# One written-out stream of steps for all four batches, with self attention tiles in rising order

## The chip, the cores and the metric

The kernel runs on one core of a Trainium2 chip. The time is the device time of one launch in microseconds. Weights and inputs come from HBM and the result goes back there.

## What is computed

x is (4, 1024, 256) in fp32, the context (4, 154, 256). Per batch there is a cross attention with 16 heads of 16, then a layer norm, then a block with causal self attention and a mixture of eight experts of which each token uses the best one:

```python
q, k, v = heads(x @ Wq.T + bq), heads(ctx @ Wk.T + bk), heads(ctx @ Wv.T + bv)
x = layernorm(x + softmax(q @ k.T / 4) @ v @ Wo.T + bo)
h = rmsnorm(x); q, k, v = h @ Wq + bq, h @ Wk + bk, h @ Wv + bv   # 16 query, 4 key heads
q, k = rmsnorm(rope(q)), rmsnorm(rope(k))
o = causal_softmax(q @ k.T / 4) @ v
x = x + (o * sigmoid(o @ Wg + bg)) @ Wo + bo
h2 = rmsnorm(x); e = argmax(h2 @ Wr + br)
out = x + expert_e(h2)       # W1[e]: 256 to 1024, gated, W2[e]: 512 to 256
```

## The kernel before

A batch is eight tiles of 128 tokens. The work falls into three stages: attention for all batches, routing (one-hot sums that give each token its place among the experts' tiles), and 39 expert tiles in a loop. Only the first stage is changed.

The attention stage is a list of steps, each a tuple of kind, number and tile. All five engines go through the same list and issue what is theirs of each step, so the list is the order of every engine's queue:
- "x" (x_step, r = 0 to 18) is cross attention, layer norm, projection, rope and key preparation of one tile. r = 3 splits q into bf16 parts on VectorE and SP issues its DMA transpose (into Qx). r = 4 to 6 are score rows for the maximum (L772), r = 7 transposes the shifts (L777), r = 8 copies them into Qx (L1168), r = 13 and 14 are the layer norm, r = 15 the normed row (DVE L1190) and its transpose on PE (L718), r = 17 the projections' reading, r = 18 the key parts and their DMA transpose into Kst. "key" (three per tile, L825 twice and L829) are the cross scores.
- "ctx" (r = 0 to 5) are keys and values of the context of a batch: r = 0 the projections on PE (L733 to L740), r = 1 their reading on VectorE, r = 2 and 4 transposes on PE (L749), r = 3 and 5 their reading into Kx (DVE L1134).
- "scores" and "values" (L845, L862) are one pair of query tile and key tile, in two halves. The exponentials (ACT L998) stand between them, and for the pair on the diagonal, which comes first in its tile, a mask on GpSimd (POOL L647). "prep" splits the queries of a tile, "flush" copies the sums out of ps_o, "tail" (r = 0 to 7) is everything from the division to the logits: r = 4 makes base and lets SP store it, r = 5 h2, r = 7 the logits.

Steps are put into slots: slot s holds what the table of starts gives for s, and inside a slot the table RANK sorts. A cross tile k starts at slot 5k and is spread over 22 slots by X_AT. The list is made three times:
- the prologue (51 slots) has only cross attention of batch 0,
- the body, a hardware loop of three passes (51 slots each), has self attention of batch b and cross attention of batch b + 1,
- the epilogue has only self attention of batch 3.

In a section with self attention, pairs run one per slot from slot 2 to slot 37, with query tiles in the order TILE_ORDER:

```python
TILE_ORDER = (5, 0, 7, 2, 6, 1, 4, 3)
X_START = (0, 5, 10, 15, 20, 25, 30, 35)
SLOTS = 51
```

The late steps of tiles 6 and 7 (slots over 50) are carried into the next section as "late". Because a section starts with tile 5, cross attention of the whole batch is nearly done before it. Values of the next batch are kept in Va_next; the step "swap" copies them to Va at a section's start. In the loop, addresses and semaphore values depend on the loop's register.

PSUM results are handed out in turns: two of 1024 words (ps_u: scores, keys, ctx) and three of 512 (ps_m, everything else); PE waits until the one before in its turn was read. SP's queue holds every DMA: transposes, rows of x for the batch after next, stores of base and h2, the even experts of W1 at the start of the epilogue (L526), one expert's b12 in each tail of the epilogue (L569), the odd W1 and W2 at the end.

## Time and profile before

| | |
|---|---|
| runs | 1336.64, 1343.03, 1346.98 us; median 1343.03 |
| profiled execution | 1340.17 us |
| its span, first to last instruction | 1338.4 us |
| mean granted TensorE clock | 0.888 |
| PE, VectorE, ScalarE, GpSimd busy | 1070.2, 790.7, 557.0, 461.9 us |

All durations that are read from the trace belong to the profiled execution. Its span is 1.8 us shorter than its own time; what lies around the span is not in the trace. Many buffers of the attention stage lie in the rooms of W1, W2 and b12, which are loaded late; the profile and the order call all of them W or b (q_tok, Qx, x rows, xn and so on). E are the exponentials. A granted clock of 1 is 2.4 GHz on TensorE, 0.5 is 1.2 GHz.

### The profile page before, as it was taken

The page shows a single profiled execution, that of the slowest core. Times are in us where ns is not written, and L with a number is a line of the kernel's source. Part 1 is how long each engine was busy: PE and PEld are TensorE (multiplying, and loading weights), DVE is VectorE, ACT ScalarE, POOL GpSimd, SP SyncE. Part 2 cuts the span into 40 slices and gives each one's busy share as a digit, 9 for nine tenths or more (in the row PEclk, how much of TensorE's full clock was granted, in tenths as well). Part 3 has the DMA queues.
Part 4 walks back from the last instruction along what each step waited for, and adds up shares of the span by engine and source line. Part 5 has one row for each costly group of instructions (what it writes and reads, how often), then busy time and mean ns, then how long its engine had stood idle before and what let it go on. Part 6 is the DMA issues. An engine that isn't in the chain of part 4 may idle for free. (4 is left out here: it accounts for less than half of the span.)

```text
span 1338.4 us, 25407 instructions
## 1 busy us (share of the span) xinstructions
PE 1070.2 (80%) x6994; PEld 597.0 (45%) x6995; DVE 790.7 (59%) x2093; ACT 557.0 (42%) x849; POOL 461.9 (35%) x626
## 2 busy tenths in 40 slices
PE   3756658888887698888668988875999749999996
PEld 2544533444445344444443544443233326666664
DVE  3687767467766756776756567766333354444442
ACT  0222225555543265656225565642677412222221
POOL 3144343143342423343333143533311113443442
PEclk8778778899987799999878899987999859999998
DMA  6112113123211233231213223224235362222221
GB/s 185 43 40 32 45 29 68 44 56 69 49 44 37 40 59 68 64 71 41 41 35 68 52 49 68 57 55 158 40 90 128 123 235 60 69 67 71 64 69 36
DMA packets 186724, 90.92 MB, mean 68 GB/s; under 512 B 157616, under 2 KB 179632, under 8 KB 186576
## 3 DMA queue, kind: packets, MB, share of 16 engines
q1 hardware_dynamic: 181616, 74.14, 23.1%
q0 software_dynamic: 4992, 15.34, 3.8%
q8 instruction: 60, 0.98, 0.3%
q14 instruction: 56, 0.46, 0.1%
HBM read 37.94 MB, written 13.76 MB: 39 GB/s over the span
## 5 line engine op out<-in xcount | busy, mean ns | idle before, releaser
L998 ACT ACTIVATE E<-ps_u 128x1024 f32<-128x1024 f32 (+1 forms) x384 | 369.3, 989 | 318.4 <-PE ps_u L845 176.2
L862 PE MATMUL ps_o<-E,Va 128*32 128x512 f32 x1152 | 187.8, 635 | 6.5 <-POOL E L647 6.5
L845 PE MATMUL ps_u<-W 97*128 97x512 bf16 x416 | 132.6, 408 | 15.6 <-ACT E L998 9.2
L939 PE MATMUL ps_u<-W,E 128*128 x312 | 142.3, 599 | 0.6 <-DVE E L1356 0.6
L723 PE MATMUL ps_m<-b 128*128 128x256 f32 (+1 forms) x384 | 127.1, 457 | 18.4 <-DVE mx L1158 11.3
L647 POOL TENSOR_SCALAR_AFFINE_SELECT E<-E 128x1024 f32<-128x1024 f32 x64 | 72.0, 1127 | 157.0 <-ACT E L998 157.0
L984 ACT ACTIVATE b<-ps_m 128x256 f32<-128x256 f32 (+1 forms) x128 | 54.0, 438 | 159.1 <-PE ps_m L718 104.9
L613 POOL TENSOR_TENSOR h_rs<-safe_h_rs,minus_half 128x20 f32<-128x20 f32 x32 | 117.8, 3683 | 2.7
L1158 DVE TENSOR_REDUCE mx<-ps_m 128x3 f32<-128x462 f32 x192 | 102.8, 578 | 27.0 <-PE ps_m L772 25.2
L718 PE MATMUL ps_m<-identf,b 128*128 128x128 f32 x320 | 58.3, 290 | 52.8 <-DVE b L1190 31.9
L723 PEld LDWEIGHTS ps_m<-b 128*128 128x128 f32 x384 | 72.0, 204 | 42.3 <-DVE mx L1158 13.5
L984 ACT ACTIVATE ps_u<-b 128x1024 f32 x39 | 40.0, 1028 | 121.2 <-DVE E L1367 94.6
L825 PE MATMUL ps_u<-W,Kx 128*128 128x128 bf16 x512 | 45.8, 257 | 48.6 <-DVE W L1168 46.3
L939 PEld LDWEIGHTS ps_u<-W,E 128*128 128x128 f32 x312 | 57.0, 193 | 58.1 <-issue 58.1
L845 PEld LDWEIGHTS ps_u<-W 97*128 (+1 forms) x416 | 34.2, 104 | 105.5 <-issue 98.8
L950 PE MATMUL ps_m<-W,E 128*128 x312 | 73.9, 380 | 0.9 <-DVE E L1371 0.9
L718 PEld LDWEIGHTS ps_m<-identf,b 128*128 128x128 f32 x320 | 38.6, 146 | 77.0 <-DVE b L1190 26.1
L772 PE MATMUL ps_m<-Kx,W 96*128 96x154 bf16 x512 | 56.3, 237 | 17.3 <-DVE b L1195 6.9
L862 PEld LDWEIGHTS ps_o<-E,Va 128*32 128x32 f32 x1152 | 29.1, 110 | 87.6 <-issue 52.2
L611 POOL TENSOR_SCALAR safe_x_rs<-s_ss 128x1 f32<-128x1 f32 x32 | 7.3, 229 | 167.4 <-ACT W L1039 167.1
L825 PEld LDWEIGHTS ps_u<-W,Kx 128*128 128x128 bf16 x512 | 38.6, 117 | 56.5 <-DVE W L1168 27.9
L950 PEld LDWEIGHTS ps_m<-W,E 128*128 128x128 f32 x312 | 56.3, 190 | 7.7 <-issue 1.6
(189 smaller groups left out, 1778.6 us busy)
## 6 DMA issues: line engine op xcount, KB each, us to landing
W<-in_L_ffn_W SPq DMA_DIRECT2D x8, 1024.0 KB, 8.4
W<-in_x SPq DMA_DIRECT2D x40, 128.0 KB, 2.3
b<-in_b SPq DMA_DIRECT2D x8, 640.0 KB, 4.2
token_rows<-base SPq DMA_DIRECT2D x32, 128.0 KB, 1.7
token_rows<-h SPq DMA_DIRECT2D x32, 128.0 KB, 1.7
W<-in_L_ffn_W SPq DMA_DIRECT2D x8, 512.0 KB, 8.5
b<-in_xw SPq DMA_DIRECT2D x4, 256.0 KB, 4.6
ctxT<-in_ctxT SPq DMA_DIRECT2D x5, 154.0 KB, 2.4
```

The lines of the kernel that those rows point to most:

```text
L613: pool.tensor_tensor(dst, safe[done][:, 0:w], minus_half[:, 0:w], ALU.pow).then_inc(ev(done), 1)
L647: pool.affine_select(out=e3, in_=e3, compare_op=ALU.is_ge, fill=0.0, base=0, pattern=[[0, 1024 // P], [1, P]], channel_multiplier=-1).then ...
L718: mm = pe.transpose(dst[:, k * P:(k + 1) * P], src[:, k * P:(k + 1) * P], identf[:])
L723: mm = pe.matmul(dst, xT_[:, k * P:(k + 1) * P], w[:, k], start=(k == 0), stop=(k == 1), skip_group_check=True)
L825: mm = pe.matmul(dst[:, (h % 8) * P:(h % 8 + 1) * P], Kx[:, h, 0:P], q[:, h], start=True, stop=True, skip_group_check=True)
L845: mm = pe.matmul(dst[:, (g % 2) * 512:(g % 2) * 512 + 512], keys, Qs[n % N_QS][0:RS + 1, HQ * g:HQ * g + HQ].rearrange("p h n -> p (h n)") ...
L862: mm = pe.matmul(ps_o[32 * g:32 * g + 32, :], Va[:, i, g], E[e][:, (g % 2) * 512:(g % 2) * 512 + 512], start=(r == FIRST[n]), stop=(r == l ...
L939: mm = pe.matmul(dst, xT[i][:, k * P:(k + 1) * P], w, start=False, stop=(k == 1), skip_group_check=True)
L950: mm = pe.matmul(ps_m[2][:, 0:D], actT[:, k * P:(k + 1) * P], w, start=(k == 0), stop=(k == 3))
L984: return act.activation(dst, src, ACT.Copy, scale=scale)
L998: act.activation(E[e][:, 0:width], ps_u[i][:, 0:width], ACT.Exp).then_inc(rd, 1)
L1158: dve.tensor_reduce(out=mx[:, 3 * c:3 * c + n], in_=src, axis=AX.X, op=ALU.max).then_inc(rd, 1)
```

## The change

The three sections, their loop, and everything that depended on the loop's register go. One function makes one list for all batches, in which each step also carries its batch, and all engines run through it written out. Cross attention of batch b starts at slot 47b. Self attention tiles go in rising order. A tile's first pair stands four slots after the last cross step of the same tile, or right behind the pairs of the tile before, whichever is later; a tail starts right behind its flush, but four slots behind the tail before. RANK, X_AT and TAIL_AT stay.

Beside the order:
- Va is two buffers by parity of the batch, so the copy of "swap" goes; from batch 2 on VectorE waits for so_T before it writes values.
- The copy of the shifts into Qx (r = 8) becomes two copies of eight heads, and the first "key" waits for the first alone. Qx is chosen by the running tile number. At r = 3 VectorE waits until the transpose of the tile before has landed.
- W1 of the even experts is issued by ScalarE, in the tail of the last tile of batch 2, and all eight b12 by ScalarE in the tail of tile 5 of batch 3.
- The semaphore steps "alone" in the attention stage go.

```diff
-TILE_ORDER = (5, 0, 7, 2, 6, 1, 4, 3)
-PAIRS = [(n, i) for n, j in enumerate(TILE_ORDER) for i in (j, *range(j))]
+PAIRS = [(n, i) for n in range(ST) for i in (n, *range(n))]
...
-SLOTS = 51
+X_EVERY, X_BATCH = 5, 47
...
+def x_start(X):
+    return X_BATCH * (X // ST) + X_EVERY * (X % ST)
...
+    for b in range(B):
+        for r in range(CTX_STEPS):
+            at(X_BATCH * b + r, "ctx", r, 0, b)
+    for X in range(T):
+        for r in range(X_STEPS):
+            at(x_start(X) + X_AT[r], "x", r, X % ST, X // ST)
+        for n in range(3):
+            at(x_start(X) + X_AT[8], "key", n, X % ST, X // ST)
+    pair, tail = -1, -TAIL_EVERY
+    for Y in range(T):
+        b, n = Y // ST, Y % ST
+        pair = max(pair, x_start(Y) + X_AT[18] + 3)
+        for r in range(2):
+            at(pair - 2, "prep", r, n, b)
+        for p in range(FIRST[n], FIRST[n] + n + 1):
+            pair += 1
+            for half in range(2):
+                at(pair, "scores", p, half, b)
+                at(pair + 1, "values", p, half, b)
+        at(pair + 1, "flush", 0, n, b)
+        tail = max(pair + 2, tail + TAIL_EVERY)
+        for r in range(TAIL_STEPS):
+            at(tail + TAIL_AT[r], "tail", r, n, b)
+    for s in sorted(slots):
+        yield from sorted(slots[s], key=rank)
...
-                if n == 0:
-                    pe.wait_ge(ev("shiftT"), X + 1)
+                if n < 2:
+                    pe.wait_ge(ev("shiftT"), 2 * X + n + 1)
...
+                    if r == 5 and Y == 3 * ST - 1:
+
+                        act.wait_ge(ev("base"), Y + 1)
+                        act.wait_ge(ev("s_ps"), 2 * len(PAIRS) * 3)
+                        for e in range(0, NE, 2):
+                            act.dma_start(W1[:, e], a["L0_ffn_W1"][e].rearrange("(k p) n -> p k n", p=P)).then_inc(s_big, 16)
+                    if r == 5 and Y == T - 3:
+
+                        act.wait_ge(ev("q_hat"), T)
+                        for e in range(NE):
+                            act.dma_start(b12[:, e], a["b12"][e:e + 1].to_broadcast([P, 2 * HID + D])).then_inc(s_bias, 16)
...
-                    dve.tensor_copy(Qx[k % 2][RS:P], nmT[RS:P].to_broadcast([P - RS, H, P])).then_inc(ev("shiftT"), 1)
+                    for n in range(2):
+                        dve.tensor_copy(Qx[X % 2][RS:P, 8 * n:8 * n + 8], nmT[RS:P].to_broadcast([P - RS, H // 2, P])).then_inc(ev("shiftT"), 1)
...
+                    if X > 0:
+                        dve.wait_ge(s_qx[(X - 1) % 2], 16 * ((X - 1) // 2 + 1))
```

How PE's queue moves around the fourth cross tile of batch 0 (slot 25; L825, L829 and then L785 are its keys and values). Before, only cross attention stands there:

```order
L723 MATMUL ps_m<-b 128x256 x4
L777 MATMUL ps_m<-identb,nmx 32x128
L825 MATMUL ps_u<-W,Kx 128x128 x16
L829 MATMUL ps_u<-W,Kx 32x128 x16
L785 MATMUL ps_m<-E,b 32x128 x16
L791 MATMUL ps_m<-E,b 128x128 x4
L772 MATMUL ps_m<-Kx,W 128x154 x6
L718 MATMUL ps_m<-identf,b 128x128 x8
L772 MATMUL ps_m<-Kx,W 128x154 x6
```

Now the same piece (L727 are scores, L741 values, the L603 on W a tail's first transposes, L708 and L712 keys):

```order
L608 MATMUL ps_m<-b 128x256 x4
L660 MATMUL ps_m<-identb,nmx 32x128
L727 MATMUL ps_u<-W 128x512 x4
L708 MATMUL ps_u<-W,Kx 128x128 x16
L712 MATMUL ps_u<-W,Kx 32x128 x16
L741 MATMUL ps_o<-E,Va 32x512 x4
L668 MATMUL ps_m<-E,b 32x128 x16
L674 MATMUL ps_m<-E,b 128x128 x4
L655 MATMUL ps_m<-Kx,W 128x154 x6
L603 MATMUL ps_m<-identf,b 128x128 x4
L603 MATMUL ps_m<-identf,W 128x128 x4
```

The one pair of self attention tile 0 came in ahead of the keys, its values ahead of the cross values, and its tail follows. The next scores of self attention stand five slots further on.

At the end of the prologue PE's queue read so (L733 to L740 are the context of batch 1, the single L718 row is the normed row of a late tile, L845 the first scores):

```order
L723 MATMUL ps_m<-b 128x256 x2
L479 UNCONDITIONAL_BRANCH
L479 ISA
L426 ISA
L733 MATMUL ps_u<-b,ctxT 128x256 x4
L735 MATMUL ps_u<-b,ctxT 26x256 x2
L740 MATMUL ps_u<-b,ctxT 26x256 x8
L483 ISA
L807 ISA
L718 MATMUL ps_m<-identf,b 128x128 x2
...
L845 MATMUL ps_u<-W 128x512
```

And now, in slots 47 and 48 (L617 to L624 are the context):

```order
L727 MATMUL ps_u<-W 128x512 x2
L757 MATMUL ps_m<-W,w_gate 128x256
L617 MATMUL ps_u<-b,ctxT 128x256 x4
L619 MATMUL ps_u<-b,ctxT 26x256 x2
L624 MATMUL ps_u<-b,ctxT 26x256 x8
L603 MATMUL ps_m<-identf,b 128x128 x6
L727 MATMUL ps_u<-W 128x512 x2
L741 MATMUL ps_o<-E,Va 32x512 x4
L727 MATMUL ps_u<-W 128x512 x2
```

The context's projections now stand among pairs, and the transposes of late cross tiles too. The next scores come one slot behind the context's projections, so they need a PSUM result that VectorE has to read first.

ScalarE's queue in the tail of tile 5 of batch 3 (L873 are exponentials):

```order
L859 ACTIVATE W<-ps_o 128x512
L873 ACTIVATE E<-ps_u 128x1024
L859 ACTIVATE h2T<-ps_m 128x256
L927 DMA b<-in_b 128x1280 x8
L873 ACTIVATE E<-ps_u 128x1024 x4
L859 ACTIVATE W<-ps_m 128x256
```

Before, these eight transfers stood one by one in SP's queue ahead of the stores of base, and ScalarE had no transfer at all.

## Rows read from the trace of the kernel before

**Rows 1.** The page: busy us, share of the span, instructions of each engine.
```profile
PE 1070.2 (80%) x6994; PEld 597.0 (45%) x6995; DVE 790.7 (59%) x2093; ACT 557.0 (42%) x849; POOL 461.9 (35%) x626
```

**Rows 2.** Windows: stretch, length, busy us of PE, PEld, DVE, ACT, POOL; PE clock; DMA share, GB/s.
```profile
0.00:1067.00 1067.00, 832.18 (x6096) 451.13 (x6097) 673.82 (x1847) 492.38 (x770) 369.30 (x470) 0.88 0.27 63
1067.00:1338.00 271.00, 237.99 (x899) 145.86 (x898) 116.87 (x246) 64.60 (x79) 92.60 (x156) 0.93 0.27 88
0.00:96.00 96.00, 52.98 (x416) 37.49 (x417) 56.60 (x148) 14.78 (x28) 30.63 (x51) 0.77 0.34 88
96.00:174.00 78.00, 50.40 (x454) 37.12 (x454) 59.40 (x167) 18.59 (x37) 32.69 (x39) 0.76 0.20 40
375.00:425.00 50.00, 38.00 (x284) 24.42 (x284) 33.65 (x101) 16.34 (x35) 16.46 (x22) 0.78 0.14 38
489.00:733.00 244.00, 196.70 (x1524) 106.57 (x1524) 167.70 (x460) 123.01 (x193) 89.90 (x112) 0.92 0.25 54
489.00:622.00 133.00, 114.92 (x929) 60.46 (x929) 91.92 (x250) 80.56 (x123) 50.17 (x65) 0.99 0.26 59
622.00:669.00 47.00, 33.41 (x284) 22.23 (x284) 33.71 (x100) 16.32 (x35) 16.68 (x22) 0.90 0.19 40
669.00:695.00 26.00, 14.82 (x108) 9.60 (x108) 16.30 (x48) 4.26 (x11) 7.85 (x11) 0.76 0.20 44
695.00:733.00 38.00, 33.55 (x205) 14.27 (x203) 25.77 (x63) 21.86 (x26) 15.21 (x15) 0.84 0.33 60
938.00:1049.00 111.00, 105.51 (x536) 37.10 (x536) 38.14 (x108) 81.21 (x108) 27.56 (x31) 0.98 0.34 83
1049.00:1067.00 18.00, 11.09 (x48) 6.72 (x46) 4.63 (x15) 5.17 (x13) 1.58 (x4) 0.77 0.37 109
```

**Rows 3.** PE in order of time: last keys (slots 40, 45; slot 10 of two passes).
```profile
404.45 0.62 PE L829 MATMUL ps_u<-W,Kx 128*32 128x128 bf16 x16 [0.51 <-ACT E L998]
...
425.51 0.62 PE L829 MATMUL ps_u<-W,Kx 128*32 128x128 bf16 x16 [0.35 <-ACT E L998]
...
488.59 0.41 PE L829 MATMUL ps_u<-W,Kx 128*32 128x128 bf16 x16 [0.57 <-ACT E L998]
...
732.51 0.41 PE L829 MATMUL ps_u<-W,Kx 128*32 128x128 bf16 x16 [0.57 <-ACT E L998]
```

**Rows 4.** PE at a seam in order of time, and its groups to 1075 us.
```profile
451.56 0.69 PE L718 MATMUL ps_m<-identf,b 128*128 128x128 f32 x2 [5.99 <-DVE b L1190]
...
L733 PE MATMUL ps_u<-b,ctxT 128*128 128x256 f32 x32 | 13.5, 580 | 19.5 <-DMA b<-in_xb 11.8 <-issue 7.7
```

**Rows 5.** PE's waits (us, times, longest), and groups of PE and DVE.
```profile
PE ps_u L825 <- DVE W L1168: 46.3, 23, 3.9
PE ps_m L718 <- DVE b L1190: 31.9, 4, 10.0
...
PE ps_o L862 <- POOL E L647: 6.5, 12, 1.1
...
L845 PE MATMUL ps_u<-W 97*128 97x512 bf16 x416 | 132.6, 408 | 15.6 <-ACT E L998 9.2 <-DVE Kx L1134 6.3
...
L1168 DVE COPY W<-nmT 32x2048 bf16<-32x2048 bf16 x32 | 23.8, 744 | 1.1
```

**Rows 6.** SP's queue in order of time: even W1, one b12, W2.
```profile
921.10 2.20 SPq L526 DMA_DIRECT2D W<-in_L_ffn_W  x4
...
1063.11 0.34 SPq L569 DMA_DIRECT2D b<-in_b  x1
...
1067.54 15.44 SPq L582 DMA_DIRECT2D W<-in_L_ffn_W  x8
```

**Rows 7.** The window in which the even W1 is transferred.
```profile
921.00:932.00 11.00, 6.02 (x48) 4.15 (x40) 6.77 (x18) 1.36 (x3) 5.63 (x6) 0.81 0.91 356
```

**Rows 8.** DMA issues of 489 to 622: form, count, us to landing.
```profile
W<-W SPq DMA_TRANSPOSE x5, 3.6
```

**Rows 9.** POOL's power instructions: duration ns min/median/max, first and last start.
```profile
L613 POOL TENSOR_TENSOR h_rs<-safe_h_rs,minus_half x32: 3565/3677/4101, 70.1 to 945.1; 128x20 f32<-128x20 f32 x32
```

More of the change, by code:

```diff
@@ L50 @@
 RANK = {name: n for n, name in enumerate((
-    ("swap", 0), ("scores", 0), ("values", 0), ("values", 1), ("tail", 7), ("flush", 0), ("tail", 6),
+    ("scores", 0), ("values", 0), ("values", 1), ("tail", 7), ("flush", 0), ("tail", 6),
     ("tail", 4), ("scores", 1), ("x", 1), ("tail", 2), ("tail", 1), ("prep", 0), ("prep", 1), ("ctx", 0),
@@ L56 @@
     ("x", 2), ("x", 0)), 1)}
-def tail_starts():
-    out = []
-    for n in range(ST):
-        end = LEAD + FIRST[n] + TILE_ORDER[n] + 2
-        out.append(max(end, out[-1] + TAIL_EVERY if out else 0))
-    return out
-def prep_starts():
-    out = [LEAD + FIRST[n] - 3 for n in range(ST)]
-    for n in reversed(range(ST - 1)):
-        out[n] = min(out[n], out[n + 1] - 2)
-    return out
-def slot(s, second, first):
-    tails = tail_starts()
-    p = s - LEAD
-    if second:
-        if s == 0:
-            yield "swap", 0, 0
-        for half in range(2):
-            if 0 <= p < len(PAIRS):
-                yield "scores", p, half
-            if 0 < p <= len(PAIRS):
-                yield "values", p - 1, half
-        for n in range(ST):
-            if p == FIRST[n] + TILE_ORDER[n] + 1:
-                yield "flush", 0, n
-        for n in range(ST):
-            for r in range(TAIL_STEPS):
-                if s == tails[n] + TAIL_AT[r]:
-                    yield "tail", r, n
-        for n in range(ST):
-            at = prep_starts()[n]
-            if n == 0:
-                if s == 0:
-                    yield from (("prep", 0, 0), ("prep", 1, 0))
-            elif s == at:
-                yield from (("prep", 0, n), ("prep", 1, n))
-    if first:
-        if s < CTX_STEPS:
-            yield "ctx", s, 0
-        yield from first_steps(s, "x")
-    if second:
-        yield from first_steps(s + SLOTS, "late")
@@ L127, in frees @@
 def frees(step):
-    kind, r, _ = step
+    kind, r, _, _ = step
     return kind == "ctx" and r % 2 == 1
 def rank(step):
-    kind, r, k = step
+    kind, r, k, _ = step
     if frees(step):
         return 0
-    name = (kind, k) if kind in ("scores", "values") else ("x" if kind == "late" else kind, r)
-    return RANK.get(name, 50)
-def order(second, first):
-    for s in range(SLOTS):
-        yield from sorted(slot(s, second, first), key=rank)
+    return RANK.get((kind, k) if kind in ("scores", "values") else (kind, r), 50)
@@ new lines, in order, with at @@
+def order():
+    slots = {}
+    def at(s, *step):
+        slots.setdefault(s, []).append(step)
+    for b in range(B):
[23 more added lines that the diff above has]
+        yield from sorted(slots[s], key=rank)
@@ L201, in at, with __init__ @@
-    def at(self, sec, b, name):
-        i, k = self.place[sec, name]
-        if sec == "body":
-            k = k + self.uses["pro"][i] + b * self.uses["body"][i]
-        elif sec == "epi":
-            k = k + self.uses["pro"][i] + (B - 1) * self.uses["body"][i]
+    def __init__(self, steps, n, sems, names):
+        self.sems, self.place = sems, {}
+        turn = 0
+        for step in steps:
+            for name in names(step):
+                self.place[name] = (turn % n, turn // n)
+                turn += 1
@@ L207, in at @@
+    def at(self, *name):
+        i, k = self.place[name]
         return i, self.sems[i], k, k + 1
@@ L470, in link @@
                 self.n += 1
[L471 to L491 removed]
+                self.eng.wait_ge(self.sem, self.n)
         def row(b, j, of):
[L495 to L497 removed]
+            return of[:, (b % 2) * ST + j]
         block = ctx.enter_context(nc.Block())
@@ L581, in _ @@
+                if kind == "tail" and r == 5:
+                    sp.wait_ge(ev("h2"), X + 1)
+                    sp.dma_start(rows_dram[X * P:X * P + P, 0:D], h2[:]).then_inc(s_st, 16)
+            for e in range(1, NE, 2):
+                sp.dma_start(W1[:, e], a["L0_ffn_W1"][e].rearrange("(k p) n -> p k n", p=P)).then_inc(s_big, 16)
             for e in range(NE):
@@ L644, in do @@
+                if kind == "scores" and PAIRS[r][1] == PAIRS[r][0]:
+                    _, rd, _, after = turns[U].at("s", r, k, b)
+                    e, _, _, _ = e_turns.at("s", r, k, b)
                     pool.wait_ge(rd, after)
-                    alone(pool)
                     e3 = E[e][:].rearrange("p (h n) -> p h n", n=P)
```

552 lines of the change are left out of this document (219 added, 333 removed).

## The prediction

> **What bounds the kernel now.** I read the page first for the share of each engine, then the busy time by stretch, then TensorE's waits, then the instructions in order of time where the waits are long. TensorE (PE) is busy 1070.2 of 1338.4 us, VectorE (DVE) 790.7, and no other engine reaches half [rows 1]. A mean over the span hides that stages have different limits, so the stretches decide [rows 2]. The attention part ends at 1067, with the last logits. Routing and experts take the other 271 us; the change does not touch them, and they should stay.
>
> A slot is one value of s in the order. Keys of cross tile k stand in slot 5k+10 of their section, scores in slots 2 to 37. So L829, the last keys of a tile, dates the slots: one pass of the loop body (51 slots) goes from 488.59 to 732.51, 243.9 us [rows 3]. Four kinds of stretch are in [rows 2]:
> - cross attention alone (96 to 174): PE 50.40 of 78 us, DVE 59.40, clock 0.76. These are 21 slots of 4.2 steps, 3.7 us each.
> - both (489 to 622, 25 slots of 10.3 steps): PE 114.92 of 133, or 0.864; 5.3 us a slot at clock 0.99.
> - the seams between sections, one of them 669 to 695: PE 14.82 of 26. At each seam PE stands still once before L718, released by DVE L1190 [rows 4]: that is the normed row of a late cross tile, at the end of a chain through all engines with nothing else queued on PE. The four stops are 31.9 us [rows 5]. At the loop's back edges PE also stands by "issue" before L733, 7.7 us in all [rows 4].
> - self attention alone (938 to 1049, 36 pairs): PE 105.51 of 111, 3.08 us a pair.
>
> So PE sets the pace where both streams run, and latency and DVE where cross attention runs alone. PE's idle time, 1067-832.2 = 235 us [rows 2], is all that an order can win back.
>
> **What moves.** Counted from the two orders: before, 144 pair slots are 36 alone or nearly so (epilogue) and 108 beside cross attention; 97 slots hold cross steps and no pair. After there are 222 slots instead of 204; 129 hold a pair and cross steps, 15 a pair alone, 67 cross steps alone. The first scores stand in slot 25. A batch begins every 47 slots instead of 51. Each batch has 22 slots (25 to 46, then 72 to 93 and so on) with 12 pairs, since small tiles are used up sooner than new keys come, then 24 slots with a pair each, and one that only finishes.
>
> Now each stretch of the new order at a price from a stretch of before:
> - slots 0 to 24 are the old prologue's, step for step: 96 us [rows 2].
> - slots 25 to 46: ten without a pair hold 6.4 steps. Body slots 40 to 44 hold 5.6 and took 425.51-404.45 = 21.1 us [rows 3], 4.2 each; I take 4.3. Twelve with a pair hold 9.3. A pair slot cost 4.7 with 6.9 steps (eight of them from 695 to 733) and 5.3 with 10.3 [rows 2], but the sparse stretch 622 to 669 had clock 0.90, so I take 5.4. Sum 43+65 = 108.
> - slots 47 to 71: ten with 8.9 steps at 5.2, fourteen with 9.5 at 5.3, the last at 4.1: 52+74+4 = 130.
> - slots 72 to 93 repeat 25 to 46, but with the tails of the batch before (6.8 and 9.7 steps): 10 x 4.5 + 12 x 5.5 = 111. So a period is 241, against 244 now, and there are three: 723.
> - slots 188 to 197, cross attention running out: 10 x 4.6 = 46. Slots 198 to 211: 14 pairs at 3.08, 43 us [rows 2].
> - the drain from last scores to last logits is 18 us now [rows 2]. Its last tail starts two slots after the flush; after, at once: 16.
> Sum 96+108+723+46+43+16 = 1032.
>
> Four edits beside the order:
> - The second context step (C1) now stands ahead of a pair's scores, so PE waits until DVE has read the projections. The like wait of scores on L1134 is 6.3 us for three bodies [rows 5]. 0 to 6.3; I take +3.
> - The even W1 (4 x 1 MB) goes from SP, ahead of an idle seam, to ACT's queue in slot 172, among live transposes; the eight b12 go as one bunch to ACT in slot 204. Issuing cost SP 2.20 us for four W1 and 0.34 for one b12, but 15.44 for eight W2 behind a full queue [rows 6]. ACT is 81.21 of 111 us busy where the b12 go [rows 2], and can't hide it all. 2.2+8x0.34 is 5, and 12x1.93 is 23, so the ends are 0 and 23, and I take +5. The W1 transfers filled the DMA engines for 11 us (0.91 busy) [rows 7]: a transpose behind them is late by 0 to 11 us. A transpose of cross attention lands 3.6 us after its issue [rows 8] and has a slot or more to spare: +3.
> - The row of shifts is copied in two halves, and the first keys wait for one. PE waits 46.3 us in 23 stops on that copy of 744 ns [rows 5]. At 0.35 us a stop that gives back up to 8, and nothing where DVE is late anyway: -4, ends -8 and +2 for 32 more DVE instructions.
> - Loop registers, back edges, the copy of Va and the small semaphore steps go. PE stands 7.7 us for the back edges [rows 4]; the slot prices from 489 to 669 hold none of it, so nothing more is taken off: 0, and no reason for a loss. An end of -8 for sequencer time that no row shows.
> That makes 1032+3+5+3-4 = 1039. DVE's new wait for the transpose of the tile before (s_qx) costs nothing: it was issued five slots, about 20 us, earlier. Queued behind it would be all of DVE's slot, and PE behind that; a transpose that lands in 3.6 us is long done.
>
> Against this sum stands one from PE's work. 832 us are busy to 1067; slots 0 to 24 (53), the pure pairs (41) and the drain (10) keep theirs, and 728 remain. The old body ran at 196.7/244 = 0.806 (489 to 733) [rows 2]; without stops at seams it must be above that, and it can't pass 0.864. At 0.83: 877 us, and 96+877+59 = 1032. At 0.864 it is 998 and at 0.806 1058. A third count, taking away only the 31.9 and 7.7 us at the seams, gives 1027. I take 1032: 35 us less than now.
>
> The profiled execution took 1340.2, its span and 1.8 around it; so 1305 for one like it, and 1343-35 = **1308 us** against the median of the runs, which is 3 us above the profiled one.
>
> Two rules of the Trainium skill speak against parts of this. Where 3 of 10 slots hold a pair (375 to 425) the granted clock was 0.78 and the stretch took 50 us; at 622 to 669, the same ten slots a pass later, with 0.90, 47 [rows 2]. The Trainium skill, TensorE: Matmul & The Clock Gate, "HAM oscillation — how this bites in real kernels", says that idle gaps that keep coming back drop the array from 2.4 to 1.2 GHz each time, which four more such stretches would invite. By that rule they would take 6% more, 26 us over the four, and the sum would be 1058. By the row of 622 to 669 nothing is added. The Trainium skill, DMA: Bandwidth & Descriptors, "Issuing engines are not separate DMA queues", says that transfers of all issuing engines run on the same 16 and interleave; by it, moving W1 to ACT saves only issue time and the transposes pay, at worst the 11 us above.
>
> **Rivals.**
> - Dense everywhere. PE runs at 0.864 from slot 25 to 197, and every term added for the edits is hidden: 998+271+2, so 1274 against the median. For it: 0.864 is what 25 slots in a row reach. Against: ten slots of each 22 have no pair.
> - The gain goes nowhere. Cross attention alone sets the length of the 22 slots, at a body's old 0.806 and the lower clock: 1058, and with late transposes (11) 1069: 1334 to 1345, no change or next to it. For it: DVE has 33.71 of 47 us in 622 to 669, as much as PE [rows 2], and the slots are more.
> - Slower: small tiles are a chain. A small tile begins with its masked pair. Its values wait for the exponentials on ACT and the mask on POOL, which stands behind the 3.68 us power of a cross tile (L613) [rows 9]. In long tiles the next pair's scores hide that; for tiles 0 to 4 in the new order nothing of their own does. With 20 such tiles at the full 3.7 us it is +74 against the forecast, 1382. It eats the whole gain from 35/20 = 1.8 us a tile. Against: PE now waits for POOL only 6.5 us in all before values [rows 5], though the small tiles are among these too; cross steps fill the slot.
> That the order does not do what it says has no chance: on PE's stream the first scores stand 28 slots earlier.
>
> **Chances.** Forecast 0.62, dense 0.13, no gain 0.13, slower 0.12. The forecast alone spans 1285 to 1329. The range reaches to the dense case below and the no-gain case above: 1270 to 1345. What can be told from no change is about 1%, 13 us: faster below 1329.6, slower above 1356.5. That gives faster 0.73, same 0.15, slower 0.12.
>
> **What would show it.** After: keys of batch 1, tile 0 (slot 57) at about 258 and then every 241 us; last logits near 1032; no stop of PE above 5 us behind the normed row; slots 25 to 46 in 108 us or so. The forecast fails if that stretch passes 140 us, if the PE wait for POOL before values grows from 6.5 to over 40 us, or if routing and experts are longer than 271 us.

## The result and the profile after

The changed kernel takes 1246.65 us, median of 4 runs (1241.97 to 1247.62); the kernel before takes 1339.84 beside it. The ratio is 0.929, with a 95% interval of 0.924 to 0.934. So it gains 93 us, where 35 were forecast and 1270 was the low end of the range. The profiled execution took 1241.97 us.

The page's busy line after, for [rows 1]:

```profile
PE 1031.9 (83%) x6994; PEld 572.8 (46%) x6995; DVE 802.4 (65%) x2121; ACT 557.9 (45%) x849; POOL 469.6 (38%) x626
```

TensorE (PE) executes the same 6,994 matmuls and is busy 38 us less with them. The span fell by 98.2 us (1338.4 to 1240.2), so the other 60 us are idle time of PE: 268.2 before, 208.3 now. Busy time times the granted clock is the same (1070.2 x 0.888 = 950, 1031.9 x 0.922 = 951), so the 38 us are the same work at a higher mean clock. Next the windows after, for [rows 2]: the first four end at last keys of batches 1, 2 and 3 (tile 0) and of the last tile of all, the fifth at the last scores, the sixth at the last logits.

```profile
0.00:244.00 244.00, 176.28 (x1411) 104.52 (x1412) 182.38 (x492) 95.33 (x154) 100.72 (x134) 0.90 0.32 76
244.00:468.00 224.00, 190.67 (x1524) 103.14 (x1524) 170.41 (x466) 122.53 (x193) 91.55 (x112) 0.95 0.25 58
468.00:698.00 230.00, 196.33 (x1524) 105.23 (x1524) 171.06 (x469) 123.35 (x193) 91.67 (x114) 0.92 0.25 53
698.00:870.00 172.00, 144.43 (x1161) 80.42 (x1161) 123.98 (x347) 89.69 (x144) 67.91 (x83) 0.91 0.30 77
870.00:953.00 83.00, 76.57 (x442) 28.77 (x442) 34.76 (x96) 58.65 (x82) 24.23 (x29) 0.98 0.34 100
953.00:969.00 16.00, 8.89 (x36) 4.48 (x34) 3.54 (x13) 3.72 (x9) 0.79 (x2) 0.76 0.15 39
969.00:1240.20 271.20, 238.74 (x898) 146.25 (x898) 116.28 (x244) 64.59 (x79) 92.71 (x156) 0.93 0.27 86
```

Routing and experts are as long as before (271). All of the gain lies ahead of them. A period, 244 or more before, is 224 and 230 now. PE's work from 0 to the last logits fell from 832.18 [rows 2] to 793.2 us, its idle time from 235 to 176.

The order of time on PE divides the gain best. Here are the last keys of the last cross tile and the last scores, first before, then after:

```profile
918.83 0.62 PE L829 MATMUL ps_u<-W,Kx 128*32 128x128 bf16 x16 [0.35 <-ACT E L998]
...
1048.69 0.61 PE L845 MATMUL ps_u<-W 97*128 97x512 bf16 x2
```
```profile
244.20 0.41 PE L712 MATMUL ps_u<-W,Kx 128*32 128x128 bf16 x16 [0.67 <-ACT E L873]
...
870.44 0.41 PE L712 MATMUL ps_u<-W,Kx 128*32 128x128 bf16 x16 [0.49 <-ACT E L873]
...
953.20 0.60 PE L727 MATMUL ps_u<-W 97*128 97x512 bf16 x2
```

The cross attention stream ends 48 us earlier, and what follows it up to the last scores is 47 us shorter (82.8 against 129.9). How much PE had done by the last keys differs too. e9_no_alone, one of the experiments below, has the old order without the loop and reaches its last keys at the same time. Here are the stretches up to the last keys, e9_no_alone first, then after:

```profile
0.00:870.60 870.60, 674.28 (x5436) 386.71 (x5437) 617.12 (x1692) 402.60 (x640) 331.86 (x426) 0.90 0.27 58
```
```profile
0.00:870.40 870.40, 707.71 (x5620) 393.31 (x5621) 648.20 (x1771) 431.29 (x682) 352.25 (x440) 0.92 0.28 66
```

In the same time the new order has PE busy 33 us longer, with 184 more matmuls: pairs that used to stand at the end now fill idle time ahead of it.

PE's waits after (us, times, longest), for [rows 5]:

```profile
PE ps_u L708 <- DVE W L1053: 26.0, 26, 3.2
...
PE ps_m L603 <- DVE mx L1042: 23.6, 13, 2.4
...
PE ps_o L741 <- POOL E L534: 6.9, 7, 2.9
```

The wait for the row of shifts fell from 46.3 to 26.0 us. The four stops of up to 10 us behind the normed row are gone: in the attention part no wait of PE passes 5 us except one of 11.7 for the first load. The wait for POOL's mask ahead of values is 6.9 for 6.5 before.

### The profile page after: what moved, and what is told of

It is laid out like the page before. It is cut to its first block and busy times, and to the rows that moved or that the text cites. A ratio compares the mean times of both kernels' runs of the same rounds, so it can differ in the third digit from the quotient of the medians.

```text
span 1240.2 us, 21228 instructions
## 1 busy us (share of the span) xinstructions
PE 1031.9 (83%) x6994; PEld 572.8 (46%) x6995; DVE 802.4 (65%) x2121; ACT 557.9 (45%) x849; POOL 469.6 (38%) x626
## 5 line engine op out<-in xcount | busy, mean ns | idle before, releaser
L873 ACT ACTIVATE E<-ps_u 128x1024 f32<-128x1024 f32 (+1 forms) x384 | 368.7, 989 | 263.6 <-PE ps_u L727 180.6
L741 PE MATMUL ps_o<-E,Va 128*32 128x512 f32 x1152 | 175.2, 628 | 7.5 <-POOL E L534 6.9
L727 PE MATMUL ps_u<-W 97*128 97x512 bf16 x396 | 123.4, 402 | 10.3 <-ACT E L873 10.2
L534 POOL TENSOR_SCALAR_AFFINE_SELECT E<-E 128x1024 f32<-128x1024 f32 x64 | 76.1, 1202 | 63.3 <-ACT E L873 63.3
L825 PE MATMUL ps_m<-W,E 128*128 x312 | 73.9, 380 | 0.9 <-DVE E L1240 0.9
L708 PE MATMUL ps_u<-W,Kx 128*128 128x128 bf16 x512 | 45.5, 248 | 29.6 <-DVE W L1053 26.0
L727 PEld LDWEIGHTS ps_u<-W 97*128 97x128 bf16 x396 | 29.9, 103 | 85.8 <-issue 66.4
L1225 DVE COPY E<-ps_m 128x256 f32<-128x256 f32 x39 | 16.6, 425 | 73.0 <-PE ps_m L603 73.0
L603 PE MATMUL ps_m<-identf,b 128*128 128x128 f32 x320 | 53.7, 280 | 11.2 <-DVE b L1028 3.6
L741 PEld LDWEIGHTS ps_o<-E,Va 128*32 128x32 f32 x1152 | 26.4, 110 | 76.8 <-issue 56.8
L727 PE MATMUL ps_u<-Qs,W 97*128 97x512 bf16 x180 | 58.4, 415 | 4.0 <-ACT E L873 4.0
L825 PEld LDWEIGHTS ps_m<-W,E 128*128 128x128 f32 x312 | 56.3, 190 | 7.7 <-issue 1.6
```

The lines of the kernel that those rows point to most:

```text
L534: pool.affine_select(out=e3, in_=e3, compare_op=ALU.is_ge, fill=0.0, base=0, pattern=[[0, 1024 // P], [1, P]], channel_multiplier=-1).then ...
L603: mm = pe.transpose(dst[:, k * P:(k + 1) * P], src[:, k * P:(k + 1) * P], identf[:])
L727: mm = pe.matmul(dst[:, (g % 2) * 512:(g % 2) * 512 + 512], Kst[0:RS + 1, b % 2, g, i * P:(i + 1) * P], Qs[(ST * b + n) % N_QS][0:RS + 1, ...
L741: mm = pe.matmul(ps_o[32 * g:32 * g + 32, :], Va[b % 2][:, i, g], E[e][:, (g % 2) * 512:(g % 2) * 512 + 512], start=(r == FIRST[n]), stop= ...
L825: mm = pe.matmul(ps_m[2][:, 0:D], actT[:, k * P:(k + 1) * P], w, start=(k == 0), stop=(k == 3))
L873: act.activation(E[e][:, 0:width], ps_u[i][:, 0:width], ACT.Exp).then_inc(rd, 1)
```

## The experiments

Each run is given by its ratio to the kernel before, measured beside it. The table collects what the order of time shows in each profiled execution: the last keys of the last cross tile, from there to the last scores, and from there to the end of the span (a difference of the row and the span). PE idle is the span less PE's busy time. Read the last three columns together: a kernel can take longer because PE waits more, or because the same matmuls run at a lower granted clock. In all of these kernels busy time times clock lies between 930 and 951.

| kernel | ratio | interval | last keys | to last scores | rest | PE idle | PE busy | PE clock |
|---|---|---|---|---|---|---|---|---|
| before | 1 |  | 918.8 | 129.9 | 289.7 | 268.2 | 1070.2 | 0.888 |
| e1_unrolled | 0.972 | 0.967 to 0.977 | 882.2 | 129.7 | 289.8 | 257.3 | 1044.3 | 0.907 |
| e9_no_alone | 0.963 | 0.959 to 0.967 | 870.6 | 129.9 | 289.9 | 252.2 | 1038.2 | 0.908 |
| after | 0.929 | 0.924 to 0.934 | 870.4 | 82.8 | 287.0 | 208.3 | 1031.9 | 0.922 |
| e7_sp_issue | 0.925 | 0.921 to 0.930 | 867.2 | 81.5 | 286.2 | 210.0 | 1025.0 | 0.927 |
| e10_shift15 | 0.963 | 0.958 to 0.967 | 871.0 | 130.6 | 286.4 | 237.2 | 1050.8 | 0.905 |
| e2_sections | 0.997 | 0.994 to 1.001 | 912.8 | 137.7 | 287.7 | 274.3 | 1063.9 | 0.881 |
| e3_late_start | 1.006 | 1.003 to 1.009 | 896.3 | 167.5 | 286.3 | 288.0 | 1062.1 | 0.876 |

**The loop alone, e1_unrolled.** The kernel before, its order untouched, with the loop over batches written out.

```
-            with eng.Fori(0, B - 1) as b:
...
-                        eng.reg_mov(copy_of_b, b)
-                        batch = eng.snap(copy_of_b, min_val=0, max_val=B - 2)
-                    do("body", batch, step)
+            for b in range(B - 1):
+                for step in sections["body"]:
+                    do("body", b, step)
```

> The kernel before with its loop written out, same order, same steps. Theory A (the gain lies in the order of the steps, written-out code is worth its back edges): PE's 7.7 us of issue stops before L733 go, 1328 to 1336 us. Theory B (static addresses and no loop are a large part of the 93 us): below 1300 us, with the stretch of 25 dense slots shorter than 133 us.

1303.3 us, ratio 0.972: 37 us from an edit that the prediction priced at 0 with an end of -8. The back edges had shown 7.7 us [rows 4]. The rest is spread over the body: its two full passes went from 255 and 244 to 235 and 237 us. The first of them before (the second stands in [rows 2]), and both in e1_unrolled:

```profile
234.00:489.00 255.00, 207.40 (x1540) 111.97 (x1540) 168.52 (x460) 123.61 (x194) 89.63 (x112) 0.87 0.24 52
```

```profile
229.00:464.00 235.00, 192.12 (x1536) 105.08 (x1540) 166.88 (x460) 123.34 (x194) 89.99 (x112) 0.93 0.28 55
464.00:701.00 237.00, 195.11 (x1532) 105.15 (x1526) 166.33 (x460) 122.92 (x193) 89.87 (x112) 0.92 0.25 55
```

The order of every instruction that computes is the same, so nothing but the loop's own instructions and what hangs on them can differ. Much of what hangs on them is the clock: in the first pass PE's busy time fell from 207.40 to 192.12 us for the same work, at 0.93 for 0.87. Over the whole span 26 us of the gain are busy time and 11 us idle time. Nor did the dense stretches carry the loop's cost evenly. From the last keys of tile 0 to those of tile 5, the three passes took 141.1, 133.6 and 139.5 us before and 132.2, 135.4 and 135.5 now; two thirds of the gain lie in the sparse slots and seams between.

**What in the loop costs, e8_copies.** The loop kept, and the batch number copied ahead of every step.

```
-                    if n % 8 == 0:
+                    if n % 1 == 0:
```

> The kernel before, its loop kept, with the batch number copied to a register ahead of every step instead of every eighth. The instruction list of TensorE grows by 168 register instructions in the loop body, 504 in three executions; the other engines' lists grow by 15 to 25. Running the loop body written out took some 1,430 such instructions from TensorE and 37 us. If register instructions on TensorE's queue are what the loop cost, 504 more cost 37 x 504 / 1430 = 13 us: 1353 us, ratio 1.010. If it was the three back edges or the loading of code, nothing: ratio 0.998 to 1.002.

1347.2 us against 1339.7 beside it, ratio 1.007 (1.005 to 1.010): 8 us by the medians, 10 by the ratio, from 504 more register instructions on PE's queue, 15 to 19 ns each. At that rate the 1,430 that writing out removed would be 21 to 27 of the 37 us, an estimate that takes the cost as proportional to their number. The traces warn against it: against before, PE's idle time rose by 17 us in the profiled execution (285.5 for 268.2) while its busy time fell by 13 (1057.5, clock 0.898), where e1_unrolled won most of its gain in busy time. So register instructions on PE's queue cost something; how the 37 us divide among them, the back edges, the other queues and the clock, no run shows.

**The lone increments, e9_no_alone.** e1_unrolled without the increments of a semaphore that stand alone ahead of instructions in the attention part.

```
             def statistics(own, n, src):
-                alone(dve)
                 own.link(dve.bn_stats(stats[n][:], src))
-                alone(dve)
```

The same goes for the six on SyncE and the one on PE.

> The kernel before with its loop written out (as in the run e1_unrolled, ratio 0.972), and without the semaphore increments that stood alone ahead of some instructions of the attention stage on DVE, TensorE and SyncE (the change removed these too). My prediction priced them at 0. If that holds, ratio 0.970 to 0.975. If they carry a part of the 57 us between e1_unrolled and the changed kernel, they are 64 instructions on DVE in the statistics and 8 on TensorE per run, at the most 0.2 us each when they lie on the chain: 3 to 15 us less, ratio 0.961 to 0.970.

1289.8 us, 0.963 against 0.972. The intervals lie just apart, 13.5 us by the medians; the table has 11.6 us ahead of the last keys. Half of it is busy time (6 us), half idle time (5 us). (The expectation's count was low: 64 calls with two each are 128 on DVE. By the pages 240 instructions went in all.)

**The same increments in the changed kernel, e12_alone_back.** Put back where the kernel before has them.

> The changed kernel with the lone semaphore increments of the attention stage put back where the kernel before has them: 2 ahead of each of the 64 pairs of statistics instructions on VectorE, one ahead of each transpose, of the ctx load and of the row stores on SyncE, one on TensorE for each of the 8 turns of the context keys. The kernel before, written out, ran 13 us faster without them (1303 against 1290 us). If they cost the same here, 1260 us. If that gain hung on the stops at the sections' seams, which the changed kernel lacks, 1247 to 1250 us.

1268.7 us, ratio 0.948 (0.944 to 0.953), clear of the changed kernel's interval: 22 us by the medians, 26 by the ratio, more than either theory, for 215 more instructions by the pages. PE's busy time rose from 1031.9 to 1049.8 us for the same matmuls, at a clock of 0.906 for 0.922:

```profile
PE 1049.8 (83%) x6994; PEld 578.2 (46%) x6995; DVE 800.7 (63%) x2121; ACT 558.9 (44%) x849; POOL 466.8 (37%) x626
```

So some 18 of the 27 us between the profiled spans are slower matmuls and not waits. The increments cost; how much by themselves and how much by the clock can't be read off.

**The end, e10_shift15.** The changed kernel with pairs, preparations and tails 15 slots later.

```
-        pair = max(pair, x_start(Y) + X_AT[18] + 3)
+        pair = max(pair, x_start(Y) + X_AT[18] + 18)
```

> The changed kernel with every pair, tail and preparation 15 slots later against its own cross tile (rule: start of the tile's last cross step + 18 instead of + 3). The small self attention tiles still follow each other no faster than every five slots, the order still rises, but self attention of a batch begins only when its fourth or fifth cross tile is done, and the pairs of a batch overlap the next batch's cross tiles more. Theory P (what counts is that the small tiles are spread: packed one behind another, as in e3_late_start and e2_sections, their short chains of preparation and tail stop TensorE): in the middle nothing changes, and only the start without pairs and the end without cross work grow by 15 slots: 15 x (4.0 - 3.0) = 15 to 30 us, 1262 to 1277 us. Theory E (it is the overlap of a batch's pairs with its own cross tiles that counts, so that a later start loses it as e3_late_start did): over 1300 us.

1288.1 us, 0.963: between the theories. In its order of time on PE the last keys stand where the changed kernel has them, and all that is lost comes behind them:

```profile
870.96 0.41 PE L712 MATMUL ps_u<-W,Kx 128*32 128x128 bf16 x16 [0.49 <-ACT E L873]
...
1001.60 0.60 PE L727 MATMUL ps_u<-W 97*128 97x512 bf16 x2
```

130.6 us instead of 82.8 are 47.8 for 15 slots, 3.2 each, next to the 3.08 of a pair alone [rows 2]. The expectation took 4.0-3.0 us a slot, as if pairs left the start at that price and nothing else changed. They did leave something there: the last keys of tile 7 of batch 0 came at 174.93 for 188.38, those of tile 0 of batch 1 at 238.45 for 244.20:

```profile
174.93 0.41 PE L712 MATMUL ps_u<-W,Kx 128*32 128x128 bf16 x16 [0.23 <-ACT E L873]
...
238.45 0.41 PE L712 MATMUL ps_u<-W,Kx 128*32 128x128 bf16 x16 [0.61 <-ACT E L873]
```
```profile
188.38 0.41 PE L712 MATMUL ps_u<-W,Kx 128*32 128x128 bf16 x16
```

The periods behind took it back, 232 and 232 us for 224 and 230. Of the 47.8 us between the two spans 29 are idle time of PE and 19 busy time, at a clock of 0.905 for 0.922. So what the early start buys is idle time filled ahead of the last keys, and with it an end in which fewer pairs are left without cross attention beside them. e9_no_alone has the same last keys (870.6) and the same long end (129.9) with the order of before. From there to the changed kernel PE's idle time falls by 44 us and its busy time by 6, so this gain is hardly one of the clock.

**Sections and a late start, e2_sections and e3_late_start.** Both are the changed kernel with self attention of a batch begun only after its cross attention; e2_sections also has the old 51 slots.

```
-X_EVERY, X_BATCH = 5, 47
+X_EVERY, X_BATCH = 5, 51
...
-        pair = max(pair, x_start(Y) + X_AT[18] + 3)
+        pair = max(pair, x_start(ST * (b + 1)) + 1)
```

> The changed kernel with sections again: a batch every 51 slots, and self attention of a batch starts one slot after the next batch's cross attention does, tiles rising. Everything beside the order stays as changed. Theory A: the prologue of cross attention alone and the epilogue of self attention alone are back, so most of the gain goes, 1300 to 1330 us. Theory B (what stands beside the order gained): it stays below 1275 us.

e3_late_start has instead `pair = max(pair, x_start(ST * b + ST - 1) + X_AT[18] + 3)` and 47 slots.

> The changed kernel, a batch every 47 slots, no seams, but self attention of a batch starts only when its last cross tile is done. Theory A1 (the early start is the larger part): cross attention alone takes about 234 us to slot 60, three periods of about 227, 36 pairs alone 111, drain 16, together 1042 to the last logits, 1310 to 1320 us. Theory A2 (the seams and the shorter period are the larger part): 1260 to 1285 us.

1338.9 and 1350.7 us: both lose the whole gain though they are written out and have no lone increments. Both are slower than any of their theories had (1330 and 1320 at most). Two things show. The end is 167.5 us in e3_late_start, since all 36 pairs start after the last cross tile: 85 us over the changed kernel, more than I had allowed. And both also end cross attention later (896 and 913) than e9_no_alone, which has sections too, but the mixed order of tiles (870.6). In e2_sections the stops behind the normed row are back, and longer than the 31.9 us of [rows 5]; its waits of PE:

```profile
PE ps_m L603 <- DVE b L1075: 54.6, 4, 14.2
```

e2_sections against e9_no_alone is 49 us by the medians, of which 42 lie ahead of the last keys. Of the 48 us between their spans 22 are idle time of PE and 26 busy time (clock 0.881 for 0.908). One reading is that rising order is dear when it is packed pair behind pair, since the small tiles then bring their preparations and tails together at the seam, and that the early start makes it cheap, since small tiles come five slots apart. The two kernels also differ in the key halves and the queue of W1, which are small by the next runs, and in how the pairs lie against the cross tiles, so the reading is argued and not shown.

**The key halves, e4_one_copy.** The shifts copied once, and the keys waiting for that.

```
-                    for n in range(2):
-                        dve.tensor_copy(Qx[X % 2][RS:P, 8 * n:8 * n + 8], nmT[RS:P].to_broadcast([P - RS, H // 2, P])).then_inc(ev("shiftT"), 1)
+                    dve.tensor_copy(Qx[X % 2][RS:P], nmT[RS:P].to_broadcast([P - RS, H, P])).then_inc(ev("shiftT"), 1)
```

> The changed kernel with the shifts copied once again for all 16 heads before any key. By the prediction's term the halves are worth 4 us (0 to 8): 1247 to 1255 us. The rival is that halves are worth more where PE waits for them in nearly every tile: 15 us or more.

Ratio 0.931 (0.928 to 0.935) against 0.929 (0.924 to 0.934): no difference that these runs resolve. The wait for the shifts is 31.2 us instead of 26.0, so the halves shorten the wait they are for, by 5 us.

**The loads on the other queue, e7_sp_issue.** W1's even quarters and the b12 rows issued by SyncE at the same places, instead of by ScalarE.

```
+                if kind == "tail" and r == 5:
+                    if X == 3 * ST - 1:
...
+                            sp.dma_start(W1[:, e], a["L0_ffn_W1"][e].rearrange("(k p) n -> p k n", p=P)).then_inc(s_big, 16)
```

> The changed kernel with the loads of the even quarters of W1 and of the rows of b12 issued by SyncE at the same places of the stream, as it was before, instead of by ScalarE. My prediction put the move to ScalarE at +5 us (0 to 23). If that is right, this kernel takes 1242 us (down to 1224). Rival: the issue stops ScalarE, but TensorE hardly waits for it (after shows 3.4 us of idle ScalarE at the b12 issue and about 1 us of TensorE), and on SyncE the same issues stand ahead of transposes that TensorE needs: 1245 to 1252 us.

1236.75 us (1232 to 1240), ratio 0.925 (0.921 to 0.930): the fastest kernel of this study. The intervals overlap with the changed kernel's, so no difference is shown; the middle of the ratios, 5 us, is the size that the prediction gave this move (10 us by the medians, which were not taken side by side). What is seen of it in the changed kernel's ScalarE, in order of time (ACTq is its issuing; idle before in brackets):

```profile
799.66 2.85 ACTq L922 DMA_DIRECT2D W<-in_L_ffn_W  x4
802.85 0.42 ACT L901 ACTIVATE b<-W 128x256 f32<-128x256 f32 x1 [2.87 <-issue]
```
```profile
933.01 3.47 ACTq L927 DMA_DIRECT2D b<-in_b  x6
936.58 2.86 ACT L873 ACTIVATE E<-ps_u 128x1024 f32<-128x1024 f32 x3 [3.36 <-PE ps_u L727]
```

At these two places ScalarE stopped for 2.9 and 3.4 us.

**The number of slots, e5_batch51, e6_batch44 and e11_batch48.** One number each: `X_BATCH` 51, 44 and 48 for 47.

> The changed kernel with 51 slots per batch instead of 47; the early start, the rising order and the absence of sections are kept. The same work is spread over 12 more slots up to the last cross tile. Theory S (a slot has a price of about 4.7 us, whatever lies in it): 12 x 4.7 = 56 us more, 1303 us, and the key pass of tile 0 of batches 1, 2 and 3 comes every 240 to 245 us. Theory W (the stream runs at TensorE's work over a density near 0.85, slots only order it; a slot without a pair costs only its own TensorE work): the work is the same, so 1247 to 1262 us, and a period of 226 to 234 us.

> The changed kernel with 44 slots per batch instead of 47, all else kept: 9 slots fewer. Theory S (4.7 us per slot): 42 us less, 1205 us. Theory W (work over density): within 10 us of the changed kernel, 1237 to 1250 us, since 36 pairs a batch still fit and the slots only get fuller.

> The changed kernel with 48 slots per batch instead of 47. e5_batch51 (51 slots) took 30 us more, 2.5 us for each of its 12 further slots. If that is the price of a slot, 3 slots more cost 7 us: 1254 us. If 47 is a lucky place of the steps against each other (51 and 44 both run slower at a lower granted clock), 48 loses most of the 30 us at once: 1265 to 1277 us.

1276.4 us (0.953, 0.948 to 0.957), 1269.8 (0.947, 0.943 to 0.951) and 1273.8 (0.953, 0.949 to 0.957). In e6_batch44 the context values of the next batch are written before tile 7 has read its own, so a part of what it computes differs; the instructions and their number are the same. Both theories of a slot's price fell. 51 slots cost no more than 48, fewer slots cost as much as more, and 47 is a place of its own, as the second theory of e11_batch48 had it. Behind the last keys all three take 82.5 to 83.6 us, as at 47; they lose ahead of them, with last keys at 904.1, 898.7 and 904.1 for 870.4. The window of e11_batch48 between the last keys of tiles 2 and 3 of batch 1, and below it the changed kernel's between the same keys:

```profile
298.00:327.00 29.00, 22.62 (x169) 12.02 (x173) 19.98 (x59) 12.15 (x20) 11.15 (x14) 0.75 0.22 49
```
```profile
291.00:316.00 25.00, 20.44 (x194) 10.41 (x193) 20.06 (x56) 15.00 (x23) 12.24 (x16) 1.00 0.29 65
```

Here fewer matmuls take more busy time, at a clock of 0.75 for 1.00. The 0.75 is a mean over stretches at full and at half clock. The last ten us before the first fall, and the two stretches at half clock with the one between:

```profile
288.70:299.00 10.30, 8.10 (x68) 3.54 (x66) 9.56 (x29) 6.04 (x8) 6.67 (x8) 1.00 0.32 78
299.00:305.80 6.80, 6.35 (x47) 2.54 (x48) 3.61 (x12) 3.22 (x6) 0.79 (x2) 0.50 0.45 88
305.80:319.50 13.70, 10.72 (x75) 6.60 (x74) 8.45 (x22) 4.45 (x8) 4.64 (x4) 1.00 0.06 16
319.50:329.70 10.20, 7.84 (x51) 3.54 (x49) 9.62 (x30) 5.11 (x7) 4.95 (x7) 0.50 0.31 65
```

Ahead of both falls PE was busy some 78% of the time. Over the run its busy time is 1050.2 for 1031.9 us. So of the 31.8 us between the spans that the one slot costs, 18 are the clock and 13.5 idle time.

**Is it the thin stretch? e13_fill48 and e14_fill47.** Ahead of the fall, e11_batch48 used PE thinly (15.1 us busy of the 20 from 200 to 220). Both kernels turn the context keys three times over in batches 1 to 3, which adds work and changes nothing else.

```
-                    for h in range(H):
+                    for h in [*range(H)] * (3 if b else 1):
```

> e11_batch48 (48 slots per batch, ratio 0.953) with work added that changes nothing in the output: in batches 1 to 3 TensorE turns the context keys three times over instead of once (32 turns of 16 more per batch, some 2 x 1.1 + 2 x 0.9 = 4 us at full clock, 12 us in the run), in the stretch in which e11_batch48 showed TensorE thinly used (15.1 us busy of the 20 from 200 to 220 us, against 18.0 in the changed kernel), ahead of the fall of the granted clock to 0.89 and 0.75. Theory G (the thin stretch lets the granted clock fall, and the low clock is what the further slot costs): the granted clock of 251 to 350 us rises above 0.90, and in spite of more work the time falls, ratio 0.935 to 0.948. Theory N (the low clock is not tied to that stretch; the added work only adds): ratio 0.953 to 0.962.

> The changed kernel (47 slots) with the same added turns of the context keys, as the control of e13_fill48: here the clock was already 1.00 around them. The added 4 us per batch lie partly in TensorE's idle time: 0 to 12 us more by both theories, ratio 0.929 to 0.938. Faster than the changed kernel (below 0.925) would say that more work raises the clock in other stretches too.

1281.3 us (0.958, 0.955 to 0.961) and 1258.2 us (0.939, 0.936 to 0.943). The theory that filling the thin stretch pays fell: at 47 slots the added work cost 12 us by the medians, the upper end of the estimate, and at 48 the time did not fall. Windows of e13_fill48:

```profile
200.00:220.00 20.00, 19.47 (x147) 10.58 (x140) 11.13 (x33) 11.38 (x19) 5.97 (x9) 0.96 0.23 48
220.00:253.00 33.00, 28.64 (x202) 14.13 (x199) 21.79 (x59) 15.21 (x22) 14.54 (x17) 0.84 0.21 49
...
310.00:338.00 28.00, 22.30 (x183) 11.87 (x183) 20.48 (x59) 12.71 (x20) 10.82 (x13) 0.82 0.22 49
```

The stretch was filled (19.47 of 20 us), and the clock fell behind it all the same; between the last keys of tiles 2 and 3 of batch 1, which lie at 310.0 and 336.5 here, it was 0.82 for 0.75. The stretch that the expectation named, 251 to 350 us, had a clock of 0.95 for the 0.90 of e11_batch48, and the same steps, some 11 us later here, 0.91. The trace is that of the slowest of its six executions (1287.83 us), and 5 us behind e11_batch48 before the added work begins, so little can be read from such differences of clock. What makes 47 slots better than 44, 48 and 51 stays open: the traces show slower matmuls and more idle time there, and no run shows what starts them. Some 27 us of the changed kernel's gain hang on it.

## Why the prediction missed

The direction, the stage and the place were right, the size was not: 1308 forecast, 1246.65 measured, 61 us less. By the trace the last logits came at 968.2 where 1032 was forecast, 64 us earlier, and routing and experts kept their 271.

**The step that failed: loop registers, back edges, the copy of Va and the small semaphore steps at 0, with an end of -8.** Taken out of the kernel before, the loop is worth 37 us and the lone increments some 13 (e1_unrolled, e9_no_alone); put back into the changed kernel, the increments cost 22 to 26 (e12_alone_back). I had argued that the prices from 489 to 669 hold none of the back edges, which is so, and passed over the rest. The page of the kernel before counts 25,407 instructions, of which the busy rows hold 17,557 [rows 1]; the other 7,850 are those that it doesn't count as busy. The changed kernel has 21,228 and 17,585. I gave the difference no price.

The forecast had the last keys of cross attention at about 918 us: slot 188 at 96+108+723 = 927, less two slots at 4.6. The measured 870.4 is 48 earlier. In the old order, the two runs took the last keys from 918.8 to 870.6, also 48. That the two agree is in part luck: 44, 48 and 51 slots are written out and free of increments as well, and end cross attention 28 to 34 us later. How much of the loop's 37 us the changed kernel has is not shown, since its order was never run in a loop.

**The second step: "ten with 8.9 steps at 5.2, fourteen with 9.5 at 5.3".** In the order of time most of the 48 us lie in these dense slots. From the last keys of tile 7 to those of tile 3 of the next batch, 27 slots, I had about 140 us (130 and two slots of 5). The changed kernel took 126.6, 126.4 and 130.6: 36 us less. The start came at 96.5 for 96 us and the drain took 15 for 16. The sparse slots came nearly as forecast too, 91.9, 98.0, 100.2 and 100.2 us for 20 slots where I had 98 and three times 101. The first period in the changed kernel:

```profile
188.40:315.00 126.60, 111.68 (x898) 56.47 (x898) 92.16 (x251) 77.64 (x113) 48.29 (x62) 1.00 0.25 56
315.00:413.00 98.00, 79.02 (x632) 46.72 (x634) 78.80 (x221) 45.49 (x80) 43.48 (x52) 0.88 0.27 60
```

The price of 5.3 itself was not inflated by the loop: 25 such slots take 132 to 135 us in e1_unrolled too. It was taken over to slots with less in them. Before, PE was busy 114.92/25 = 4.60 us a slot [rows 2], here 111.68/27 = 4.14, nine tenths of it; 0.9 x 5.3 is 4.8, and 4.7 were measured. The price of 5.2 leaned on 4.7 us at 6.9 steps, and that row, 695 to 733, had a clock of 0.84 [rows 2]. PE's density also passed the 0.864 that I had called a limit: 111.68 of 126.60 us is 0.88.

**The end.** From slot 186 on I had 9+46+43+16 = 114 us; it took 97.8. Slots with a few cross steps beside a pair ran nearly at the price of a pair alone: 25 slots in 82.8 us, 3.3 each, where I took 4.6 for the first twelve. That is the other 16 of the 64.

**The count from PE's work, with 728 us of it remaining.** This count took PE's work as fixed. It came out 39 us smaller for the same matmuls, at a granted clock of 0.92 instead of 0.88. Its density was right: PE is busy 654 of 774 us from 96 to 870, 0.845, where I took 0.83 up to 0.864. So the two counts agreed at 1032 and were wrong together: both carried the clock of before.

**The early start** was worth more than the slot count gave. The order and edits of the changed kernel against e9_no_alone are 0.929 against 0.963, some 45 us, where the sum had 35 without the edits (1067-1032) and 28 with them (1039); 47 us are seen in the end. But the forecast had the gain in the periods and the seams. The period did shorten (232 and 233 in e9_no_alone, 224 and 230 now), and the first batch took as much longer (244 for 231), so that cross attention ends at the same time with more pairs done; the gain is in the pairs that no longer stand alone. Nor is its size settled: with 44, 48 or 51 slots, by the same rule of order, the gain is 23 to 30 us less.

**The small edits.** Loads on ScalarE +5: e7_sp_issue agrees within what can be told. Key halves -4: 2 to 3 by the medians, not resolved. The seam stops went, as forecast. The wait for the transpose (s_qx), put at nothing, had no run of its own.

**The rivals.** "Dense everywhere", 1274, was nearest and still 27 us too slow, and not by its mechanism: the density is 0.845 over the whole and 0.88 in the dense slots. "The gain goes nowhere" gave DVE the pace; DVE is busy 170 of 224 us. The chain of small tiles would have raised the wait for POOL to over 40 us; it is 6.9. In e2_sections, where small tiles are packed, the stops behind the normed row are 54.6 us and the wait for the mask 6.7.

**The rules.** The rule of the Trainium skill, TensorE: Matmul & The Clock Gate, "HAM oscillation — how this bites in real kernels", would have added 26 us for the four sparse stretches. The granted clock did fall there, as the rule has it: it was 0.94, 0.88, 0.85 and 0.86 over the four. But they took 390 us for 80 slots, where 401 were forecast without the rule, so the measurement decides against the 26 us here. By the Trainium skill, DMA: Bandwidth & Descriptors, "Issuing engines are not separate DMA queues", the move of W1 saves issue time alone; e7_sp_issue, with the same transfers issued elsewhere, shows no difference beyond its interval, which agrees.

## What to carry to other kernels

Give every edit a price, also the one that looks like bookkeeping: compare the instruction counts of the whole program, not of the busy rows alone. Scale the price of a slot by the work in it, and look at the clock of the row that it comes from. Split every difference between two kernels into busy and idle time of the engine that sets the pace: the same matmuls took 1025 to 1070 us here. When two streams overlap, ask how much of the second is left when the first has ended, and count the gain there (here 3.2 us for each slot of delay). Two counts that share an assumption (here PE's clock as measured before) don't check each other. And try the neighbours of a number that was picked once: 47 slots are 23 to 30 us better than 44, 48 and 51.

## What was not expected of the hardware

- 504 more register instructions on PE's queue cost 8 to 10 us, 15 to 19 ns each, though PE is idle a fifth of the time.
- Lone semaphore increments, 128 of them on DVE, cost 13 us in one kernel (240 instructions by the pages) and 22 to 26 in another (215).
- PE's busy time for the same matmuls went from 1025.0 us (e7_sp_issue, clock 0.927) to 1070.2 (before, 0.888) by the order and the small instructions around them alone, and one slot in 47 moved it by 18 us. Filling a thin stretch to 19.47 of 20 us did not keep the clock behind it (0.84).
